# Thirty-seven more products of zeros at five places of a routed feed-forward, attention, feed-forward kernel

### Which function is being tuned?

```
x = x + 0.5 * ffn(layernorm(x))
x = x + attn(layernorm(x))
x = x + 0.5 * ffn(layernorm(x))

# ffn: 8 experts, the best 2 of each token, softmax over their two logits
top_w, top_i = top_k(x @ Wg, 2)
results += w_per_expert[..., i] * (gelu(x @ W1[i] + b1[i]) @ W2[i] + b2[i])   # i = 0..7, 128 -> 512 -> 128

# attn: 16 heads of 8, causal linear attention, phi(y) = elu(y) + 1
kv_prefix, k_prefix = cumsum(k v^T), cumsum(k)
out = (q . kv_prefix) / (q . k_prefix + 1e-6), then @ Wo.T + bo
```

### Which lines change?

The counts of `keep_warm` become larger at some places and new calls come in. Per feed-forward half (f = 0, f = 1): behind the counting 8 and 12 instead of 8 and 8; between the one-hot bursts 0, 3, 3, 1, 0 and 1, 2, 3, 0, 0, 0, none before; behind the wait for the table 8 instead of 4; behind the transpose of the first gathered tile 2, none before. Behind attention's last tile come 7 and, before the last output projection, 1, into bank 7. The sum is 37 more products, 94 instead of 57. Nothing else is touched, and no wait is added or moved.

```diff
-    WARM_COUNTS, WARM_HOTS, WARM_INVERSE, WARM_EXPERTS, WARM_PREFIX = 8, 4, 4, 4, 8
+    WARM_COUNTS, WARM_HOTS, WARM_INVERSE, WARM_EXPERTS, WARM_PREFIX = (8, 12), 4, 4, 8, 8
+    WARM_GROUPS = ((0, 3, 3, 1, 0), (1, 2, 3, 0, 0, 0))
+    WARM_ROWS, WARM_LAST = 2, (7, 1)
...
-                keep_warm(WARM_COUNTS)
+                keep_warm(WARM_COUNTS[f])
                 pe.wait_ge(hi_ready, 2 * f + 1)
                 keep_warm(WARM_HOTS)
...
-                for who, a, b in HOT_GROUPS[f]:
+                for (who, a, b), fill in zip(HOT_GROUPS[f], WARM_GROUPS[f]):
                     done[who] += 1
+                    keep_warm(fill)
                     pe.wait_ge(hot_ready if who == "v" else act_hot_ready, done[who])
...
                 transposed_rows(0)
+                keep_warm(WARM_ROWS)
                 hidden(0)
...
                 attn(i)
+            keep_warm(WARM_LAST[0], 7)
             pe.wait_ge(nd_sb, NT)
             gate_3(NT - 3, done=True)
             turn_m(NT - 1)
             turn_3(NT - 2, xn_tail_bank(NT - 2))
+            keep_warm(WARM_LAST[1], 7)
             out_proj(NT - 1)
```

### Where does the old version spend its time?

The page is one execution under the profiler, slowest core; times in us unless marked ns, Lnnn a source line. Parts: engine busy times, 40 slices in busy tenths (PEclk is TensorE's granted clock), DMA queues, the critical chain, the costliest instruction groups (busy, mean ns, idle before and its releaser), DMA issues.

```text
span 311.4 us, 7866 instructions
## 1 busy us (share of the span) xinstructions
PE 286.6 (92%) x2033; PEld 239.5 (77%) x2033; DVE 163.0 (52%) x551; ACT 176.5 (57%) x643; POOL 195.1 (63%) x255
## 2 busy tenths in 40 slices
PE   8867999999999995998999999587999999999994
PEld 5434999999999774566777776443899999999863
DVE  1798123222232127699999999999332322222205
ACT  2891688886675402255455555186488887676400
POOL 7236777777777501867677887363777777777710
PEclk9585799999999997899999999956699999999999
DMA  6984666676773170000000000020876767675156
GB/s 183 311 284 115 208 187 191 192 193 187 197 215 120 42 277 29 2 0 0 2 0 4 0 1 2 35 102 15 247 197 189 194 188 196 190 211 156 49 189 234
DMA packets 22406, 41.53 MB, mean 133 GB/s; under 512 B 3937, under 2 KB 5985, under 8 KB 22370
## 3 DMA queue, kind: packets, MB, share of 16 engines
q1 hardware_dynamic: 18274, 32.68, 35.7%
q0 software_dynamic: 4096, 8.40, 9.1%
HBM read 33.72 MB, written 7.34 MB: 132 GB/s over the span
## 4 chain that ended last, share of the span: by engine, by line
PE 67%; DVE 12%; DMA 8%; ACT 4%; POOL 4%; issue 3%; SPq 1%; DVEq 0%; POOLq 0%; ACTq 0%
PE banks L1124 23%; PE banks L1133 22%; PE banks L1251 5%; PE banks L1227 3%; PE banks L1141 3%; DVE prod L981 2%; DVE local L985 2%; DMA y_back<-y_rows 2%; DMA y_back<-xn_rows,src_row 2%; ACT diag L568 2%; DMA x<-in_x_tiles 2%; POOL kv L491 2%; PE banks L1253 2%; ACT rows_sb L574 1%; PE banks L1169 1%
## 5 line engine op out<-in xcount | busy, mean ns | idle before, releaser
L612 ACT ACTIVATE h_act<-banks,w1b 128x128 f32<-128x128 f32 x312 | 89.1, 376 | 12.3 <-PE banks L1124 12.3
L1124 PE MATMUL banks<-rows_sb,w1b 128*128 (+1 forms) x624 | 86.5, 283 | 0.9 <-ACT rows_sb L595 0.8
L916 DVE SCALAR_TENSOR_TENSOR y_back<-banks,own_item,y_back 128x128 f32 x78 | 27.4, 351 | 110.2 <-PE banks L1133 110.2
L452 POOL DMA_INDIRECT y_back<-xn_rows,src_row x64 | 62.0, 968 | 32.0 <-issue 14.3
L1133 PE MATMUL banks<-w,h_act 128*128 (+1 forms) x624 | 81.8, 275 | 0.0
L1124 PEld LDWEIGHTS banks<-rows_sb,w1b 128*128 128x128 f32 x624 | 79.3, 199 | 1.8 <-issue 1.7
L468 POOL DMA_INDIRECT y_rows<-y_back,pair_row x64 | 62.7, 979 | 21.6 <-issue 15.2
L1133 PEld LDWEIGHTS banks<-w,h_act 128*128 128x128 f32 x624 | 75.6, 192 | 0.0
L491 POOL TENSOR_TENSOR kv<-qk,vx 128x1024 f32<-128x1024 f32 x16 | 31.5, 1969 | 16.2 <-DVE qk L938 16.2
L595 ACT COPY rows_sb<-banks 128x128 f32<-128x128 f32 x64 | 16.6, 266 | 34.6 <-PE banks L1141 34.6
L1251 PE MATMUL banks<-kv,tri 128*128 128x384 f32 x64 | 24.7, 508 | 1.9 <-POOL kv L491 1.9
(11 more groups left out here) (203 smaller groups left out, 405.4 us busy)
## 6 DMA issues: line engine op xcount, KB each, us to landing
w1b<-in_W1b SPq DMA_DIRECT2D x78, 258.0 KB
y_back<-y_rows SPq DMA_DIRECT2D x8, 512.0 KB, 5.5
xn_rows<-rows_sb SPq DMA_DIRECT2D x8, 256.0 KB, 2.6
rows_sb<-in_x_T SPq DMA_DIRECT2D x4, 256.0 KB, 4.0
x<-in_x_tiles SPq DMA_DIRECT2D x4, 256.0 KB, 6.1
y_back<-xn_rows,src_row POOLq DMA_INDIRECT x64, 3.4
y_rows<-y_back,pair_row POOLq DMA_INDIRECT x64
out<-x SPq DMA_DIRECT2D x4, 256.0 KB, 2.3
```

Source lines behind the costliest of these rows:

```text
L452: g.indirect_dma_start(out=xg[:, n, :], out_offset=None, in_=xn_rows[f][:, :], in_offset=bass.IndirectOffsetOnAxis(ap=src_row[:, n:n + 1], ...
L612: ins = s.activation(h_act[:, i % ACTS, c * P:(c + 1) * P], h_bank(i % RING)[:, c * P:(c + 1) * P], ACT.Gelu_apprx_tanh, bias=w1b[:, i % W ...
L916: v.scalar_tensor_tensor(out=total, in0=y_bank(r), scalar=own_item[:, bass.ds(i, 1)], in1=total, op0=ALU.mult, op1=ALU.add).then_inc(y_sb, 1)
L1124: last = mm(h_bank(r)[:, c * P:(c + 1) * P], w1b[:, q, c * P:(c + 1) * P], xgT[:, bass.ds(at[i][0], P)], start=True, stop=True)
```

### What were the times without the change?

| what | value |
|---|---|
| median of three runs | 314.88 us |
| lowest, highest | 314.67, 317.0 us |
| span of the profiled execution | 311.4 us |
| own time of the profiled execution | not recorded beside its span; the timed runs are 3.3 to 5.6 us longer than the span |
| mean granted TensorE clock | 0.929 |
| TensorE, weight loads busy | 92%, 77% of the span |
| VectorE, ScalarE, GpSimd busy | 52%, 57%, 63% |
| chain that ended last | TensorE 67%, VectorE 12%, DMA 8%, ScalarE 4%, GpSimd 4% |
| products of zeros (L1037) | 57, 20.2 us busy |

### Did it help?

New time over old: 0.9876, so faster.

| runs | before, median | changed, median | ratio, 95% interval |
|---|---|---|---|
| first comparison, 4 and 4 runs | 315.67 us | 311.45 us | 0.9876 [0.9830, 0.9921] |
| second, beside the first experiments, 35 and 12 runs | 315.24 us | 313.47 us | 0.9925 [0.9888, 0.9962] |

The change makes the kernel faster. The forecast was 313.1 us in 311.0 to 315.2, by 1.8 us. In the first comparison the gain is 4.2 us by the medians, in the second 1.8. The ratios are taken over the runs that count as fast; the quotients of the two medians are 0.9866 and 0.9944. One kernel's executions lie up to 6.5 us apart here (before: 310.86 to 317.33 us), so the two comparisons do not contradict each other. The traces say more: where the clock does the same, a stretch between two instructions that waits for no DMA repeats to about 0.15 us. Each of them is one execution, though.

What follows compares the result with a forecast made beforehand. The prediction took TensorE's half clock on the chain in both experts phases, then gathers, as the bound. Span 311.4 - 1.4 - 0.25 - 0.15 = 309.6, plus 3.5 from span to median, gave 313.1 us, range 311.0 to 315.2.

Steps and rivals of the forecast that it cites:

- Within 1%: Whole kernel: the changed time lies within 1% of the time before, faster or slower; chance 0.75.
- The bound of 3.1 us: Whole kernel: by the Trainium skill's rule of a ramp penalty below 1%, at most 3.1 us could be won, giving 311.7.
- f = 0, first items, -1.4: First expert items of f = 0: full instead of half clock until gathers of tiles 2 and 3 bind; 1.4 us won.
- I take it that the clock does not fall: One-hot bursts and table of f = 0: TensorE nearly steadily busy from 19.75 on, so its clock stays full.
- The second gate: End of f = 0: combine's loads wait for the last scatter, and GpSimd can finish at most 1.43 us earlier.
- Products of zeros cost nothing: Behind f = 0's bursts: the 12 products end at 26.6, before the first gather is there at 28.14.
- Behind attention's last tile, -0.25: Attention's tail: 8 added products delay or prevent the clock's fall at 202.2; 0.25 us won, between 0 and 0.54.
- The upper end of 0.54: Attention's tail: half of the transpose (0.47) and gate products (0.60), if both run at the full clock.
- f = 1, -0.15: First items of f = 1: tile 3's gather already sets the pace, only its transpose gets shorter; 0.15 us, at most 0.8.
- Rival 1, attention's start: From combine of f = 0 to attention's first tile: half clock shortens, 1 to 2.9 us more won, 311.1 us; chance 20%.
- the 0.5 us that the prediction named as a sign against itself: From combine to attention's first tile: a difference larger than 0.5 us would show the prediction wrong.
- The added 3.5 us: Whole kernel: the median of runs stands 3.5 us above the profiled span (314.88 against 311.4), added to the forecast span.

Runs made afterwards that it cites:

- the first experiments: The changed kernel again, unedited, and the kernel before with only f = 0's, only f = 1's or only attention's added products: 313.47, 313.93, 314.41, 314.30 us.
- whole: The changed kernel again, with no edit, timed beside the kernel before: 313.47 us against 315.24, ratio 0.9925.
- late_zeros: The changed kernel with 24 instead of 8 products of zeros behind the wait for the table in both halves: one execution, 313.34 us.
- last_only: The kernel before with only the 7 and the 1 product behind attention's last tile added: 314.30 us, ratio 0.9968.

### Why was the prediction right, and where not?

- **The range and the sign** held. "Within 1%", which had 0.75, held in one comparison (0.75%) and not in the other (1.2%). The bound of 3.1 us that is worked out there is passed once attention's start is filled too: 4.0 to 4.6 us by the medians in the four runs that have the ten products beside the change's.
- **f = 0, first items, -1.4.** The mechanism was right: half clock gone, then the gathers of tiles 2 and 3. Measured 1.3 and 1.5 us where the clock held, and 1.1 in whole. The step that holds only in part is "I take it that the clock does not fall": it held in two of six profiles with the twelve products. It rested on a profile in which the first gather was issued at 25.2 and landed at 28.0. In the others it is issued 0.4 to 2.3 us later, TensorE idles 1.8 to 2.5 us before the first transpose in spite of the twelve products, and in three of the six the clock fell just behind it for the dense work, at a loss. In a fourth, whole, it fell too but was back 3.4 us later: its first hidden products took 1.94 us instead of 1.13, and most of this vanished in the waits for the gathers.
- **The second gate** (GpSimd can finish 1.43 us earlier) was read rightly, but the next one was left out: how soon the last scatters land. The loads of combine wait for them; in four profiles they were issued 3.0 to 3.2 us behind the last scatter instead of 2.25, and `mix` came 0.3 to 0.6 us late. In the changed kernel 0.73 of 1.26 us was left, so the term of -1.4 was about twice what reached the end of f = 0.
- **Products of zeros cost nothing** where a gather covers them: right, and they may even be late (late_zeros).
- **Behind attention's last tile, -0.25.** 0.22 or 0, by where the clock fell. The upper end of 0.54 took half of both durations off; at the full clock the transpose takes 0.33 us instead of 0.47 and the gate products 0.39 instead of 0.60, so even then no more than 0.35 can come. A second 0.23 us was not foreseen (below).
- **f = 1, -0.15.** Nothing measurable, right. The 0.41 us of the table did not come again in whole (12.31 us, against 12.30 before). The new wait stood before tile 2 (1.26 us), not before tile 3 as forecast.
- **Rival 1, attention's start.** Its place and size were right (1.2 us of the "1 to 2.9"), and so was the doubt: it varies between two programs that are alike up to there. It makes up 1.23 of the 2.96 us won behind the first gather, and it is more than the 0.5 us that the prediction named as a sign against itself.
- **The base.** The sum in spans was 309.6, measured 309.3; but this agreement is luck: f = 0 gave 0.7 us less than forecast and the start came 0.9 us later, against 1.2 us more at attention, 0.3 more in f = 1's first items and 0.2 more in its routing. The added 3.5 us are two things: the 1.8 that lie outside every span, and 1.7 by which the profiled execution of before was quicker than the median.

### What carries over to other kernels?

Count the products of zeros for the longest wait of several executions, not for the one profiled. With a fill that ended about 2 us before the work the clock fell in four of six profiles, and in three of them the first items took longer than with no fill (13.2 to 14.0 us against 12.7 to 13.0); the timed runs did not show the difference. Look for the half clock on the chain of waits first: ten products at attention's start took 2.6 to 2.7 us off their stretch, more than any of the 37 took off theirs. And compare stretches between marks inside the program when the whole varies by more than the effect.

### What did the runs show of the hardware?

- **Where the clock changes is not tied to the program.** Two programs that are the same up to a place had it fall ahead of attention's first transpose in one and behind it in the other, which is worth 1.2 us here. The changed kernel itself had the full clock through the first items of f = 0 in one profile and a half clock of 3.4 us in them in the other. The Trainium skill ("TensorE: Matmul & The Clock Gate", Part 1) says of the slow products at a kernel's start that their count is "run-variable"; these traces show the same of the falls in its middle.
- **The full clock does not halve the duration of a small product.** The float32 transpose took 0.47 us at half clock and 0.33 at full in the same place, two gate products 0.60 and 0.39.
- **Two engines' order decides a VectorE time.** `picked` (128x256) takes 0.43 us when it starts just ahead of GpSimd's addition of halves (128x128), and that then takes 0.72; started 0.07 us behind it, it takes 0.67 and GpSimd's takes 0.46. Changed kernel, then last_only:

```profile
205.14 0.43 DVE L791 TENSOR_TENSOR picked<-is_rank,slot 128x256 f32<-128x256 f32 x1
205.16 0.72 POOL L424 TENSOR_TENSOR won<-won 128x128 f32<-128x128 f32 x1
```

```profile
207.74 0.46 POOL L424 TENSOR_TENSOR won<-won 128x128 f32<-128x128 f32 x1
207.81 0.67 DVE L791 TENSOR_TENSOR picked<-is_rank,slot 128x256 f32<-128x256 f32 x1
```

  The 0.24 us between the count and `src_row` came in all five profiles in which the tail before it was shortened to 7.81 us or less, and in none of the others.
- **Mean clock says little about time.** Of the changed kernel's four runs the one with the highest mean clock (0.988) was the slowest (312.88 us) and the one with 0.965 the fastest (310.70): much of the half-clock time is not on the chain. In the changed kernel's profile the clock is half from 8.5 to 18.5 us, where the chain that ended last runs over ScalarE, VectorE and DMAs alone.
